# A gated cross-attention and ternary FFN kernel: values as the stationary operand, and a rearranged gap between the stages

**Profiler page.** How to read it: one execution, slowest core, us unless ns; L and a number is a source line. 1 busy time by engine, 2 the same in 40 slices (tenths; PEclk the granted TensorE clock), 3 DMA queues, 4 the chain that set the end, 5 groups by cost and what they waited for, 6 DMA issues and landing times. The chain is left out here.

```text
span 403.9 us, 16818 instructions
## 1 busy us (share of the span) xinstructions
PE 366.2 (91%) x6616; PEld 314.0 (78%) x6616; DVE 288.2 (71%) x876; ACT 217.0 (54%) x357; POOL 254.6 (63%) x353
## 2 busy tenths in 40 slices
PE   1866999999999999999999999478699999999996
PEld 1755888888888888888888888356489898989886
DVE  8956798897897898898898887625255656465553
ACT  1424665565566566566557557213665757575750
POOL 7627365865855855855856824340879878786554
PEclk9969999999999999999999999958789999999996
DMA  5633333232332332342242012000000101010112
GB/s 151 151 91 76 81 86 80 71 95 60 82 92 52 84 97 52 80 102 52 78 104 53 17 43 56 2 2 2 2 1 28 54 26 52 26 52 28 52 32 73
DMA packets 56501, 24.40 MB, mean 60 GB/s; under 512 B 28752, under 2 KB 54288, under 8 KB 56464
## 3 DMA queue, kind: packets, MB, share of 16 engines
q1 hardware_dynamic: 55408, 23.48, 23.0%
q10 hardware_dynamic: 1056, 0.39, 0.4%
HBM read 11.27 MB, written 4.19 MB: 38 GB/s over the span
## 5 line engine op out<-in xcount | busy, mean ns | idle before, releaser
L476 ACT ACTIVATE prob<-ps_q,exp_sb 128x512 f32<-128x512 f32 x128 | 92.5, 773 | 94.2 <-PE ps_q L919 84.8
L662 DVE TENSOR_REDUCE nmax<-ps_s 128x8 f32<-128x512 f32 x128 | 82.3, 685 | 10.7 <-PE ps_s L893 7.7
L931 PE MATMUL ps_o<-v_b,prob 128*64 128x54 f32 x2048 | 73.8, 226 | 0.6 <-ACT prob L476 0.6
L931 PEld LDWEIGHTS ps_o<-v_b,prob 128*64 128x64 f32 x2048 | 65.6, 139 | 10.5 <-issue 3.3
L348 POOL TENSOR_TENSOR X<-X,attn 128x256 f32 (+1 forms) x32 | 23.4, 732 | 64.5 <-DVE attn L686 64.2
L1071 PE MATMUL ps_o<-wdT,h 128*128 128x128 f32 x496 | 61.1, 282 | 1.0 <-DVE ctx_in L829 0.9
L1071 PEld LDWEIGHTS ps_o<-wdT,h 128*128 128x128 f32 x496 | 58.2, 196 | 1.6 <-issue 1.0
L893 PE MATMUL ps_s<-km,qm 128*128 128x256 f32 x256 | 51.7, 321 | 5.0 <-issue 3.2
L893 PEld LDWEIGHTS ps_s<-km,qm 128*128 128x128 f32 x256 | 36.5, 192 | 19.3 <-DVE v_b L653 7.9
L914 PE MATMUL ps_q<-qm,km 32*64 32x256 f32 x1024 | 44.2, 402 | 5.3 <-DVE xl L733 1.6
L829 DVE SCALAR_TENSOR_TENSOR ctx_in<-ps_o,rs,X 128x128 f32<-128x128 f32 x62 | 17.5, 344 | 32.5 <-POOL rs L424 32.5
(11 more groups left out here) (132 smaller groups left out, 712.0 us busy)
## 6 DMA issues: line engine op xcount, KB each, us to landing
X<-in_x SPq DMA_DIRECT2D x16, 256.0 KB, 2.8
ctx_in<-in_ctx SPq DMA_DIRECT2D x16, 256.0 KB, 3.2
qm<-q SPq DMA_DIRECT2D x64, 64.0 KB, 2.0
km<-k SPq DMA_DIRECT2D x62, 64.0 KB, 2.0
out<-ctx_in SPq DMA_DIRECT2D x15, 256.0 KB, 2.3
mask_rep<-in_mask_BxS_ik SPq DMA_DIRECT2D x32, 64.0 KB, 3.0
wu_in<-in_L_ffn_w_up SPq DMA_DIRECT2D x1, 256.0 KB, 5.3
wd_in<-in_L_ffn_w_down SPq DMA_DIRECT2D x1, 256.0 KB, 6.2
```

The lines of the kernel that those rows point to most:

```text
L476: act.activation(prob[:, b].rearrange("p n s -> p (n s)"), ps_q[:, 512 * b:512 * b + 512], ACT.Exp, scale=cols[:, 0:1], bias=cols[:, 1:2]) ...
L662: dve.tensor_reduce(nmax[:, :, :, a], ps_s[:, 512 * (a % 2):512 * (a % 2) + 512].rearrange("p (h b s) -> p h b s", h=2, b=UB), AX.X, ALU.m ...
L931: last = pe.matmul(ps_o[64 * b:64 * b + 64, 512 * pair + 64 * n:512 * pair + 64 * n + VW], prob[:, pair * 2 + b, n, :], v_b[parity][:, at: ...
```

**Starting point.**

| what | value |
|---|---|
| profiled execution's own time | 405.69 us |
| its span | 403.9 us |
| busy: PE, PEld, DVE, ACT, POOL | 366.2, 314.0, 288.2, 217.0, 254.6 us |
| value products (L931): PE busy, weight loads | 73.8 us, 65.6 us |
| one exponential of 128x512 (L476), 128 of them | 773 ns |
| one copy of 128x512 from PSUM on ACT (L486) | 587 ns |
| `pow` for the RMS root on POOL (L417) | 1857 ns each, 16 |
| 100 to 170 us: PE, DVE, ACT, POOL busy; granted clock | 69.06, 59.55, 41.35, 47.94 us of 70; 1.00 |
| 255 to 265 us: PE busy, clock | 2.09 us of 10, 0.81 |
| 264 to 272 us: PE busy, clock | 7.02 us of 8, 0.54 |
| 284 to 290 us: PE busy, clock | 2.29 us of 6, 0.87 |
| 290 to 294 us: PE busy, clock | 4.00 us of 4, 0.50 |
| 300 to 380 us: PE busy, clock | 79.97 us of 80, 1.00 |
| 395.5 to 401 us: PE busy, clock | 5.46 us of 5.5, 0.50 |

**Reference program.**

```python
# x, ctx: (128, 64, 128); 16 heads of 8; mask (128, 64); all float32
def xattn(query, key, value, mask, ...):
    q, k, v = proj(query, Wq, bq), proj(key, Wk, bk), proj(value, Wv, bv)
    score = einsum('bhqd,bhkd->bhqk', q, k) + where(mask[:, None, None, :] == 0, NEG, 0.0)
    out = einsum('bhqk,bhkd->bhqd', softmax(score, axis=-1), v)
    return out.transpose(0, 2, 1, 3).reshape(b, s, h)
def ternary_linear(x, w):                    # w becomes -1, 0 or 1
    rms = sqrt(sum(x * x, -1)) / sqrt(d)
    return einsum('bsd,fd->bsf', x / (rms + 1e-8), w_t)
x = x + tanh(g_xattn[0]) * xattn(layernorm(x), ctx, ctx, mask, ...)
x = x + tanh(g_ffn[0]) * ternary_linear(gelu(ternary_linear(layernorm(x), w_up)), w_down)
```

**Modification.** The value product swaps its operands: `v_b` (128 x 18, one head pair) is stationary, `prob` (64 columns) moves, and four head pairs go to four strips of 32 output rows. The output is transposed, so ScalarE copies it to SBUF once a unit (`copy_values`, between the second and third exponential of the next unit), TensorE transposes it back in four 128x128 transposes (`values_back`), and VectorE normalises once a unit instead of twice, an earlier unit than before. All four maxima follow one another. GpSimd adds each unit's residual later, computes the FFN statistics one group later, and makes `ffn_norm` of groups 0 to 3 earlier. In the FFN, of four steps of the RMS scale one (the root) stays on GpSimd and three go to VectorE. For the last group the sum of squares comes earlier and the last product is written to `ps_t` and `ps_s`, without waiting for the VectorE step that read `ps_o`. At the start a memset of `km` goes from GpSimd to ScalarE, and ScalarE issues the loads of the gates and one more load of `km`; `ps_o` is zeroed once.

```diff
-                for n in range(HP):
-                    for b in range(2):
-                        at = (unit * UB + pair * 2 + b) * HP * 2 * VC + n * 2 * VC
-                        last = pe.matmul(ps_o[64 * b:64 * b + 64, 512 * pair + 64 * n:512 * pair + 64 * n + VW],
-                                         prob[:, pair * 2 + b, n, :], v_b[parity][:, at:at + VW], start=True, stop=True)
-                last.then_inc(s_pv_ps, 1)
+            def weighted_values(g, parity, unit, batches):
+
+                u = g * 2 + unit
+                pe.wait_ge(s_prob, u * UB + batches[-1] + 1)
+                if 0 in batches:
+                    need(pe, s_oT, u)
+                for b in batches:
+                    for n in range(HP):
+                        at, row, col = ((unit * UB + b) * HP + n) * 2 * VC, VP * (n % 4), TOK // 2 * (b // 2) + P * (n // 4) + S * (b % 2)
+                        last = pe.matmul(ps_o[row:row + 2 * VC, col:col + S], v_b[parity][:, at:at + 2 * VC], prob[:, b, n, :],
+                                         start=True, stop=True)
+                if batches[-1] % 2 == 1:
+                    last.then_inc(s_pv_ps, 1)
+
+            def values_back(u):
+                pe.wait_ge(s_oT, u + 1)
+                need(pe, s_attn, u)
+                for t in range(UP):
+                    for half in range(2):
+                        last = pe.transpose(ps_o[:, TOK + 2 * P * t + P * half:TOK + 2 * P * t + P * half + P],
+                                            oT_sb[:, 2 * P * t + P * half:2 * P * t + P * half + P], ident[:, :])
+                last.then_inc(s_o_ps, 1)
...
# ScalarE
+            def copy_values(u):
+                act.wait_ge(s_pv_ps, u * UP + UP)
+                need(act, s_o_ps, u)
+                act.copy(oT_sb[:, :], ps_o[:, 0:TOK]).then_inc(s_oT, 1)
...
                 for b in range(UB):
+                    if b == 2 and not (isinstance(u, int) and u == 0):
+                        copy_values(u - 1)
...
# VectorE, normalise and the step
-            def normalise(u, buf, pair):
+            def normalise(u, buf):
...
+                dve.wait_ge(s_o_ps, u + 1)
...
+                for t in range(UP):
+                    last = dve.tensor_tensor(attn[buf][:, t].rearrange("p c n d -> p n c d"), got[:, t, :, :, 0:D],
+                                             rden[buf][:, t, :, :].unsqueeze(3).to_broadcast([P, HP, 2, D]), ALU.mult)
+                last.then_inc(s_attn, 1)
...
                 if after:
                     spread_v(g, parity, 1)
+                    normalise(u - 2, 0)
...
-                maxima(u + 1, (0, 1))
-                if after:
-                    normalise(u - 1, 1, 1)
-                maxima(u + 1, (2, 3))
+                maxima(u + 1, (0, 1, 2, 3))
                 split_maxima(u + 1)
...
# GpSimd, the step
+                    residual(g * 2 - 2, 0)
...
-                residual(g * 2, 0)
-                if known(g, 1, GROUPS):
-                    ffn_scalars(g - 1, 1 - parity)
                 if isinstance(g, int) and g == GROUPS - 2:
                     ffn_norm(0, 0)
                     ffn_norm(1, 1)
                 if isinstance(g, int) and g == GROUPS - 1:
+                    ffn_norm(3, 1)
+                if known(g, 2, GROUPS):
+                    ffn_scalars(g - 2, parity)
+                if known(g, 1, GROUPS):
+                    residual(g * 2 - 1, 1)
+                if isinstance(g, int) and g == GROUPS - 2:
                     ffn_norm(2, 0)
-                    ffn_norm(3, 1)
...
# TensorE, the step and the last product
-                weighted_values(g, parity, 0, 0)
+                if known(g, 1, GROUPS):
+                    values_back(g * 2 - 1)
+                weighted_values(g, parity, 0, (0,))
                 transpose_maxima(g * 2 + 1)
+                weighted_values(g, parity, 0, (1,))
...
-                need(pe, f_y, g - 1)
+                late = g if isinstance(g, int) and g >= GROUPS - 2 else None
+                if late != GROUPS - 1:
+                    need(pe, f_y, g - 1)
...
-                    dst = ps_s[:, P * t:P * t + P] if isinstance(g, int) and g == GROUPS - 1 and t >= 2 else ps_o[:, TOK * parity + P * t:TOK * parity + P * t + P]
+                    dst = (ps_t, ps_s)[t // 2][:, P * t:P * t + P] if late == GROUPS - 1 else ps_o[:, TOK * parity + P * t:TOK * parity + P * t + P]
...
# VectorE, FFN
+            def scale(g, parity):
+
+                dve.wait_ge(f_rt, g + 1)
+                dve.tensor_tensor(rt_eps[:, :], rt[:, :], rms_eps[:, :], ALU.add).then_inc(f_eps, 1)
+                dve.wait_ge(f_eps, g + 1)
+                dve.reciprocal(rt_inv[:, :], rt_eps[:, :]).then_inc(f_recip, 1)
+                dve.wait_ge(f_recip, g + 1)
+                dve.tensor_tensor(rs[parity][:, :], rt_inv[:, :], tanh_g[:, 1:2].to_broadcast([P, GP]), ALU.mult).then_inc(f_rs, 1)
```

More of the change, by code:

```diff
@@ L55, in program @@
     VC = D + 1
-    VW = 3 * 2 * VC
+    VP = 32
     BG = 2 * GP
@@ L61, in program @@
     CONSTANTS = 9
-    LN_STEPS, NORM_STEPS, RMS_STEPS = 2, 5, 3
+    LN_STEPS, NORM_STEPS = 2, 5
     x_v = x.rearrange("(t b) s h -> (b s) t h", b=2)
@@ L139, in program @@
         km = [sb(f"km{i}", [P, UB, UP, HQ, 64], F32R) for i in range(2)]
-        v_b = [sb(f"v_b{i}", [P, BG * HP * 2 * VC + VW]) for i in range(2)]
+        v_b = [sb(f"v_b{i}", [P, BG * HP * 2 * VC]) for i in range(2)]
         exp_sb = [sb(f"exp_sb{i}", [P, BG, 2]) for i in range(2)]
@@ L145, in program @@
         prob = sb("prob", [P, UB, HP, S])
+        oT_sb = sb("oT_sb", [P, TOK])
         rden = [sb(f"rden{i}", [P, UP, HP, 2]) for i in range(2)]
@@ L191, in program @@
         s_st, s_prob, s_pv_ps = sem("s_st"), sem("s_prob"), sem("s_pv_ps")
+        s_ozero, s_oT, s_o_ps = sem("s_ozero"), sem("s_oT"), sem("s_o_ps")
         s_rden, s_attn, s_x1 = sem("s_rden"), sem("s_attn"), sem("s_x1")
@@ L195, in program @@
             sem(n) for n in ("f_bn", "f_agg", "f_stats", "f_norm", "f_centred", "f_xn"))
-        f_ms, f_rt, f_rs = sem("f_ms"), sem("f_rt"), sem("f_rs")
+        f_ms, f_rt, f_eps, f_recip, f_rs = sem("f_ms"), sem("f_rt"), sem("f_eps"), sem("f_recip"), sem("f_rs")
         f_xT_ps, f_xh, f_xl, f_up, f_gelu = (sem(n) for n in ("f_xT_ps", "f_xh", "f_xl", "f_up", "f_gelu"))
@@ L240, in load @@
                                  mask_v[b, bass.ds(g * GP, GP), :].partition_broadcast(S)).then_inc(d_ld[parity], 16)
-                if isinstance(g, int) and g == 0:
-                    sp.dma_start(gates[:, 0:1], g_xattn.partition_broadcast(P)).then_inc(d_gate, 16)
-                    sp.dma_start(gates[:, 1:2], g_ffn.partition_broadcast(P)).then_inc(d_gate, 16)
                 if isinstance(g, int) and g == 1:
@@ L256, in spread @@
                 sp.wait_ge(s_k32, g + 1)
-                for b in (range(2, UB) if isinstance(g, int) and g == 0 else range(UB)):
+                for b in (range(3, UB) if isinstance(g, int) and g == 0 else range(UB)):
                     rows = slice(32 * b, 32 * b + 32)
@@ L346, in residual @@
             def residual(u, buf):
-                pool.wait_ge(s_attn, u * UP + UP)
+                pool.wait_ge(s_attn, u + 1)
                 pool.tensor_tensor(X[:, bass.ds(u * UP, UP), :], X[:, bass.ds(u * UP, UP), :],
@@ L354, in _ @@
             pool.memset(nmax_hl[:, :, :, :, :], 0.0).then_inc(s_hl0, 1)
-            pool.memset(km[0][:, :, :, :, :].bitcast(F32), 0.0).then_inc(s_zero[0], 1)
             layer_norm(0, 0)
@@ L394, in step @@
                 if known(g, 1, GROUPS):
-                    residual(g * 2 - 1, 1)
+                    residual(g * 2 - 2, 0)
                 if known(g, 0, GROUPS - 3):
@@ L407, in step, with ffn_root @@
                 if isinstance(g, int) and g == GROUPS - 1:
+                    ffn_norm(3, 1)
[4 more added lines that the diff above has]
+                if isinstance(g, int) and g == GROUPS - 2:
                     ffn_norm(2, 0)
-                    ffn_norm(3, 1)
             groups(pool, step, GROUPS, tail=4)
-            def ffn_scale(g, parity):
-                base = g * RMS_STEPS
+            def ffn_root(g):
                 pool.wait_ge(f_ms, g + 1)
+                need(pool, f_eps, g)
                 pool.tensor_tensor(rt[:, :], mean_sq[:, :], half_exp[:, 0:GP], ALU.pow).then_inc(f_rt, 1)
[L418 to L424, removed]
             def ffn_step(i, parity):
                 if exists(i - 2):
-                    ffn_scale(i - 2, parity)
+                    ffn_root(i - 2)
                 if exists(i + 4):
                     ffn_norm(i + 4, parity)
+                if isinstance(i, int) and 1 <= i < 3:
+                    ffn_scalars(GROUPS - 3 + i, 1 - i % 2)
+            residual(GROUPS * 2 - 2, 0)
             residual(GROUPS * 2 - 1, 1)
-            ffn_scalars(GROUPS - 1, 1)
             groups(pool, ffn_step, GROUPS + 2, head=4, tail=6)
@@ L442, in _ @@
```

(101 more changed lines are left out.)

**Forecast.** TensorE was taken to bound the attention stage (busy 69.06 of 70 us), VectorE next at 59.55. Sum: 405.9 - 14 (attention) - 12 (gap) - 4 (end) = 376 us, range 365 to 389.

**Outcome.** Slower: a run takes 12.7% more time than it did.

The changed kernel took 457.69 us, the kernel before 405.79 beside it: a ratio of 1.1274, 95% interval 1.1195 to 1.1352. It is 51.9 us slower; the forecast was 376 us (365 to 389).

The account below looks back on a forecast made before the run.

Parts of the forecast that it names:

- the attention stage: Attention stage: 0.45 us saved a unit for 31 units, 14 us in all.
- the gap between the stages: Between attention and FFN: TensorE's waits of 7.91 and 3.40 us and half clock behind them shrink, 12 us less new waits.
- the end: Kernel end: last product, placed ahead, no longer starts behind a wait at half clock; end about 4 us sooner.
- The step that failed: Attention stage: VectorE loses two reciprocals a group and normalising pieces between maxima; its chain follows to some 6.7 us a unit.
- The forecast of a slower kernel: Value product: strips do not overlap, 118 ns a matmul, stage about 2.2 us a unit longer, about 455 us; slower 0.03.
- The value product: Attention stage: 2.2 us a unit becomes about 1.0, transposes back add 0.60; TensorE saves about 0.6 us a unit.

**Why the prediction was wrong.**

The forecast was 376 us: 14 won in the attention stage, 12 in the gap between the stages, 4 at the end. Measured were 457.7.

**The main cause: VectorE's in-order program waits for work that GpSimd now does last.** The change makes GpSimd compute the FFN statistics and then add a group's second residual at the end of its step, behind layer norm and mask mixing. It also moves the layer norm's aggregation on VectorE, with which GpSimd's row of work begins, behind VectorE's copy of the maxima (an edit that the shortened diff does not show). VectorE takes its FFN statistics, which need the residual, ahead of its next copy of the maxima, which TensorE needs. In the changed kernel VectorE idles 55.0 us for the residual and TensorE 44.6 us for the maxima; behind a stall of 4.2 us the granted clock is 0.50. A group grew from 15.3 to about 21 us. With the second residual between layer norm and mask mixing, `f_var` in two buffers with its wait moved one group back (and two more rounds of VectorE's loop written out), all the computation kept, the kernel took 399.7 us in place of 457.7. With the residual wait gone and the `f_var` wait left it took 434.1: both count. With the aggregation alone put back ahead of the copy of the maxima it took 438.5. The new order of GpSimd alone, in the kernel before with the old value product, gave 514.8 us in a single execution.

The clock's part of it: between the 5th and the 28th score TensorE is busy 190.3 us in the changed kernel (mean granted clock 0.85) and 168.4 us, for the same instructions, in the kernel of 399.7 us (1.00). Of the 55.0 us between these two stretches, 21.9 are work at the lower clock and 33.1 are idle time.

**The step that failed** was "VectorE loses two reciprocals a group and the pieces of normalising between the maxima, so its chain can follow, to some 6.7 us a unit". It never asked when GpSimd would deliver; the attention stage had no term for a wait at all. Measured were 10.4 us a unit in the changed kernel, and 8.0 even with both waits gone, with VectorE busy 6.6 us a unit as before (151.0 and 151.1 us over 23 units). The diff and one group of the trace before held the answer: GpSimd's operations from layer norm to the last of the FFN statistics add up to 8.9 us, and the diff put the residual behind them.

**The forecast of a slower kernel** said 455 us if the four column strips of the value product did not overlap. The number is close and the mechanism is not what happened: 16 value products take 0.64 us in the changed trace, at most 40 ns each, where strips one after another would have taken 118 by that forecast. That the time came near this number is a coincidence.

**The value product, right in kind, mis-sized.** Forecast: from 2.2 to 1.0 us a unit, plus 0.6 of transposes, 0.6 saved. Measured, rows of one unit: 0.64, 0.42 and 0.42 us, so 1.48, plus 0.60; before, two rows of 1.14. (The 2.2 came from dividing by 19.2 units; 1162 instructions at 64 a unit are 18.2 units, 2.3 us each.) That saves 0.2 us of TensorE a unit, and the busy times of the 23 units agree: 173.4 us before, 168.4 in the kernel of 399.7 us. The four strips did what was hoped: in the row of 0.64 us the 32 instructions start within 0.42 us, four every 56 ns, and the last runs 0.22 us. The forecast priced one unbroken run; the kernel issues it in three pieces, and each piece ends with such a last instruction. Instructions of 128x128 by 128 columns in the FFN of the kernel before start 112 ns apart; half of that for 64 columns is an estimated 56 ns for one, and here four start in that time.

**What the stage was worth without the waits: a loss, not 14 us.** With both waits gone, the 5th to the 28th score take 183.8 us, against 175.9 before and 238.8 in the changed kernel. TensorE is then busy 14.76 of 16.20 us in one group, where it was 14.98 of 15.10, and over the whole stretch its idle time grew from 2.5 to 15.4 us. The trace shows it waiting for VectorE's maxima. In VectorE's new order the whole normalisation and the statistics of the layer norm stand ahead of them in one row, which is the likely reason; no run changed that order, so it is argued and not shown. TensorE's saving was turned into idle time. I had also taken one unit of 7.3 us as the length of every unit; they lie between 7.3 and 7.9, and the group is 15.3 on average. Of the 24 us between the forecast and the kernel of 399.7 us, about 20 belong to the attention stage.

**The gap, right in kind, too large.** Forecast 12 us, 9.2 came. From the 28th score to the first down product of the FFN the changed kernel needs 13.1 us less (7.4 up to the 32nd score, 5.7 behind it): the waits of 7.91 and 3.40 us for GpSimd's normalisation are gone, as forecast. But 3.9 us of it come back in the first FFN steps, where the FFN statistics that were moved into them make VectorE wait 3.1 us for `f_var` and TensorE 2.29 us for VectorE, with the down product of 32 instructions at half clock behind that (0.50 from 359 to 365 us; 6.74 us in place of 3.8).

**The end, too large.** Forecast 4 us, for a last product that no longer waits or runs at half clock; measured 1.4: from the sum of squares of the group before the last to the end of the span, 12.79 us before and 11.35 after. TensorE's products now run at full clock (1.00 from 444.61 to 450.10 us), but the scale of the last group is still a chain through VectorE and GpSimd, from 450.02 to 451.86 us, behind VectorE's writing of the group before.

Sum of the stretches: 0.4 - 1.1 + 62.9 - 7.4 - 5.7 + 3.9 - 1.4 = 51.6, the difference of the spans (455.4 and 403.9) but for rounding.

**What to carry to other kernels.**

When a step's order is changed on one engine, write down for each result it delivers who takes it, and what else stands behind that taker in its own order: moving a cheap operation (here a residual of 0.7 us) to the end of a 10 us step stopped VectorE for 4.7 us and TensorE, two waits away, for 4.2 us in the group shown. When a removed wait brings less than the trace showed for it, look for a second wait on the same producer before giving up the cause: here the removal of one gave 24 us, and of both 59. And see which operations a wait counts: here it counted five, though one alone read what was to be overwritten. And relieving the bounding engine can bring nothing where the next chain binds: here TensorE's busy time from the 5th to the 28th score fell by 5.0 us with both waits gone, and its idle time grew by 12.9. So add up that chain in its new order, with its waits, before counting the gain.

**What the runs showed that was not expected.**

The wait before one write of a 128x8 tile (`f_var`) was worth some 30 to 35 us: with the residual's wait away the kernel took 434.1 us with one buffer and a wait for all five of GpSimd's operations on the group before, and 398.9 with two buffers, that wait one group back and two more rounds written out. That a second buffer is needed is not shown. In the trace of the 434.1 us kernel the one operation that reads the tile ended at 153.67 us, 0.06 behind VectorE's aggregation; a wait for it and the copy after it (done at 153.81) was not tried, and would in that group have cost about 0.2 us in place of 1.97. And the steady groups carry the clock's share: behind a 4.2 us stall, at a granted clock of 0.50, the score products of 16 instructions take 1.16 us where 0.69 is usual (at 1.00), and that unit 9.2 us where the kernel of 399.7 us needs about 8.2.
